# Summing the outer products of linear attention's foreign tiles: on GpSimd and VectorE, or all on TensorE

## The diff under test

For every foreign tile but the first, GpSimd writes the products r = 0 to 4 into five buffers and those of r = 5 to 7 into the buffers that windows 1 to 3 read, and adds nothing. VectorE adds nothing for them. TensorE multiplies r = 0 to 4 by `tri` and r = 5 to 7 by `before`, all added up in PSUM: 16 matmuls of 512 columns where there were 4. GpSimd begins the products of a tile when window 0 of the tile before is done. In the first foreign tile `upto` stays, and `rest` goes: 8 matmuls for 6.

```diff
-        rest = c2.take(KV)
+        spare_room = c2.take(KV)
         single = [c2.take(KV), sb("single_b", [P, KV])[:]]
+        first_products = [upto[0], upto[1], spare_room, single[0], single[1]]
...
+        def placed(t, r):
+            if t == NO:
+                return r - EARLY + 1
+            return LATE + BLOCK * (t - NO - 1) + r + 1
...
             def turned_outers(t):
                 n = t - NO
-                ge(pool, s("window_ps"), 2 * (CH * (t - 2) + 1) if n >= 2 else 0)
-                acc = upto[t % 2]
-                link(outer(t, 0, acc))
                 if n == 0:
+                    link(outer(t, 0, upto[t % 2]))
                     early_outer(EARLY - 1)
                     weights_low(2)
                     pool.wait_ge(s("sel_done"), 1)
-                ge(pool, s("upto_done"), n)
-                for r in range(1, EARLY) if n else ():
-                    link(outer(t, r, single[0]))
-                    link(pl.tensor_tensor(acc, acc, single[0], ALU.add))
-                for r in range(EARLY, BLOCK - WANT + 1):
-                    outer(t, r, single_at(r)).then_inc(s("place_done"), 1)
+                    for r in range(EARLY, BLOCK - WANT + 1):
+                        outer(t, r, single_at(r)).then_inc(s("place_done"), 1)
+                else:
+                    pool.wait_ge(s("window_ps"), 2 * (CH * (t - 1) + 1))
+                    for r in range(BLOCK - WANT + 1):
+                        outer(t, r, first_products[r]).then_inc(s("place_done"), 1)
...
                 if t >= NO + 2:
-                    act.wait_ge(s("place_done"), LATE * (t - NO - 1))
+                    act.wait_ge(s("place_done"), placed(t - 2, BLOCK - 1))
...
-                    pe.wait_ge(s("upto_done"), t - NO + 1)
-                    for h, at in enumerate(halves):
-                        ge(pe, s("prod_done"), 2 * (g - 1) + h + 1)
-                        mm(bank[:, h, :], tri, upto[t % 2][:, at], start=True, stop=False)
-                    pe.wait_ge(s("rest_done"), t - NO + 1)
-                    later = [rest] if t > NO else [rest, product_at(t, WANT - 1)]
...
+                    if t == NO:
+                        pe.wait_ge(s("upto_done"), 1)
+                    for r in range(1 if t == NO else BLOCK - WANT + 1):
+                        if t > NO:
+                            pe.wait_ge(s("place_done"), placed(t, r))
                         for h, at in enumerate(halves):
-                            t_ = mm(bank[:, h, :], before, products[:, at], start=False, stop=(i == len(later) - 1))
-                            if i == len(later) - 1:
+                            if r == 0:
+                                ge(pe, s("prod_done"), 2 * (g - 1) + h + 1)
+                            mm(bank[:, h, :], tri, (upto[t % 2] if t == NO else first_products[r])[:, at], start=(r == 0), stop=False)
+                    for w in range(1, WANT):
+                        pe.wait_ge(s("place_done"), placed(t, BLOCK - WANT + w))
+                        for h, at in enumerate(halves):
+                            t_ = mm(bank[:, h, :], before, product_at(t, w)[:, at], start=False, stop=(w == WANT - 1))
+                            if w == WANT - 1:
                                 t_.then_inc(s("window_ps"), 1)
...
-                    if t == 1 and c == CH - 1:
-                        sum_rest(NO)
-                    if NO <= t < NF - 1 and c == 1:
-                        sum_upto(t + 1)
-                    if NO <= t < NF - 1 and c == 2:
-                        sum_rest(t + 1)
```

More of the change, by code:

```diff
@@ L1146, in window_sums @@
                 elif c == 0:
-                    pe.wait_ge(s("upto_done"), t - NO + 1)
-                    for h, at in enumerate(halves):
-                        ge(pe, s("prod_done"), 2 * (g - 1) + h + 1)
-                        mm(bank[:, h, :], tri, upto[t % 2][:, at], start=True, stop=False)
-                    pe.wait_ge(s("rest_done"), t - NO + 1)
-                    later = [rest] if t > NO else [rest, product_at(t, WANT - 1)]
-                    for i, products in enumerate(later):
-                        if t == NO and i:
-                            pe.wait_ge(s("place_done"), LATE)
-                        for h, at in enumerate(halves):
-                            t_ = mm(bank[:, h, :], before, products[:, at], start=False, stop=(i == len(later) - 1))
-                            if i == len(later) - 1:
+                    if t == NO:
[3 more added lines that the diff above has]
+                            pe.wait_ge(s("place_done"), placed(t, r))
+                        for h, at in enumerate(halves):
+                            if r == 0:
[6 more added lines that the diff above has]
+                            if w == WANT - 1:
                                 t_.then_inc(s("window_ps"), 1)
@@ L1612, in sum_upto @@
                 more.then_inc(s("upto_done"), 1)
[L1614 to L1625, removed]
             def heads(ap):
```

## The computation

```python
q = softmax(q, axis=-1) * Hs ** (-0.5)                 # 16 heads of width 8
k_exp = jnp.exp(k - jnp.max(k, axis=2, keepdims=True))
k_exp_cumsum = jnp.cumsum(k_exp, axis=2)
kv_outer = jnp.einsum('bhtc,bhtd->bhtcd', k_exp, v)    # an 8x8 outer product per token and head
kv_cumsum = jnp.cumsum(kv_outer, axis=2)               # summed over all tokens up to t
kv = kv_cumsum / (k_exp_cumsum[..., None] + 1e-09)
xo = jnp.einsum('bhtc,bhtcd->bhtd', q, kv)
```

## Where the time went without the edit

| | before |
|---|---|
| time, median of 3 runs | 603.29 us (602.4 to 603.54) |
| profiled execution: its own time as span of the slowest core | 601.4 us |
| TensorE busy | 494.9 us (82%) |
| VectorE busy | 496.2 us (83%) |
| GpSimd busy | 358.3 us (60%) |
| ScalarE busy | 265.0 us (44%) |
| chain that ended last | PE 36%, DVE 36%, issue 16%, ACT 6%, POOL 4% |

### Profiler output for the unedited kernel

The page is one execution under the profiler, slowest core; times in us unless marked ns, Lnnn a source line. Parts: engine busy times, 40 slices in busy tenths (PEclk is TensorE's granted clock), DMA queues, the critical chain, the costliest instruction groups (busy, mean ns, idle before and its releaser), DMA issues.

```text
span 601.4 us, 6866 instructions; the slowest of 8 cores (595.9 to 601.4 us)
## 1 busy us (share of the span) xinstructions
PE 494.9 (82%) x2126; PEld 333.3 (55%) x2126; DVE 496.2 (83%) x672; ACT 265.0 (44%) x438; POOL 358.3 (60%) x322
## 2 busy tenths in 40 slices
PE   5787778558575949487999999989889998989697
PEld 3454446335243525244776777666657655756475
DVE  0699899999999999999668977878778688888743
ACT  0353415133231515133354556545245743535796
POOL 3349779995929687772045666747756643656100
PEclk8989888779688988979999999989899997989999
DMA  8610101001010100010000000000000000000001
GB/s 232 222 36 1 35 2 36 0 0 36 1 35 0 36 0 2 1 35 1 0 1 1 1 1 2 1 0 2 1 2 0 1 1 1 1 2 0 0 2 35
DMA packets 3076, 11.45 MB, mean 19 GB/s; under 512 B 416, under 2 KB 1008, under 8 KB 2784
## 3 DMA queue, kind: packets, MB, share of 16 engines
q1 hardware_dynamic: 2448, 9.84, 5.3%
q0 software_dynamic: 304, 0.51, 0.4%
q10 hardware_dynamic: 288, 0.66, 0.4%
HBM read 10.49 MB, written 0.52 MB: 18 GB/s over the span
## 4 chain that ended last, share of the span: by engine, by line
PE 36%; DVE 36%; issue 16%; ACT 6%; POOL 4%; DMA 1%; DVEq 0%; ACTq 0%; POOLq 0%
PE bank L1314 6%; PE bank L1315 5%; PE bank L1316 5%; DVE work L1594 3%; DVE x L1619 3%; DVE work L1657 3%; DVE work L1896 3%; DVE prod_b L1675 2%; DVE work L1905 2%; PE bank L1171 2%; PE bank L1345 2%; POOL h_lo L614 2%; DVE work L1651 2%; DVE work L1675 2%; DVE work L1576 2%
## 5 line engine op out<-in xcount | busy, mean ns | idle before, releaser
L614 POOL TENSOR_TENSOR h_lo<-work,h_hi 128x512 fp32r<-128x512 f32 x81 | 105.3, 1302 | 111.3 <-ACT h_hi L863 102.7
L937 ACT ACTIVATE work<-bank,vec 128x512 f32<-128x512 f32 x81 | 55.8, 688 | 88.3 <-PE bank L1316 87.9
L1896 DVE SCALAR_TENSOR_TENSOR work<-bank,vec,work 128x512 f32<-128x512 f32 x81 | 60.8, 750 | 28.8 <-ACT work L937 18.4
L1314 PE MATMUL bank<-t_hi,w_lo 128*128 128x512 f32 x162 | 79.9, 493 | 0.6 <-ACT work L854 0.6
L516 POOL TENSOR_TENSOR x<-work 128x1024 f32<-128x1024 f32 x26 | 57.6, 2216 | 33.4 <-ACT work L693 19.3
L1315 PE MATMUL bank<-t_lo,w_hi 128*128 128x512 f32 x162 | 65.9, 407 | 0.0
L1316 PE MATMUL bank<-t_hi,w_hi 128*128 128x512 f32 x162 | 65.7, 405 | 0.0
L516 POOL TENSOR_TENSOR work<-work 128x1024 f32<-128x1024 f32 x23 | 51.7, 2268 | 18.4 <-ACT work L693 11.4
L1905 DVE TENSOR_TENSOR work<-work,bank 128x512 f32<-128x512 f32 x72 | 49.5, 688 | 15.2 <-PE bank L1345 11.8
L863 ACT ACTIVATE h_hi<-work 128x512 fp32r<-128x512 f32 x81 | 50.6, 625 | 22.6 <-DVE work L1905 13.0
L1151 PE MATMUL bank<-x,shape_c 128*128 128x512 f32 x28 | 22.6, 954 | 34.6 <-DVE prod_b L1675 34.6
(11 more groups left out here) (327 smaller groups left out, 1193.2 us busy)
## 6 DMA issues: line engine op xcount, KB each, us to landing
xT<-in_keys_x SPq DMA_DIRECT2D x8, 512.0 KB, 3.7
x<-in_token_x SPq DMA_DIRECT2D x1, 1792.0 KB, 21.9
x<-in_w_moe SPq DMA_DIRECT2D x1, 1728.0 KB, 16.7
x<-in_token_x SPq DMA_DIRECT2D x1, 512.0 KB, 10.9
tern_w<-in_tern_w SPq DMA_DIRECT2D x1, 512.0 KB, 3.3
out<-work SPq DMA_DIRECT2D x4, 128.0 KB, 2.1
w_l<-in_w_l SPq DMA_DIRECT2D x1, 458.0 KB, 21.7
shape_c<-in_shape_c ACTq DMA_DIRECT2D x1, 384.0 KB, 11.5
```

What stands on the lines that cost most here:

```text
L614: pl.tensor_tensor(h_lo[v % DEEP][:], hid[v % DEEP], h_hi[v % DEEP][:].bitcast(F32), ALU.subtract).then_inc(s("h_lo_done"), 1)
L937: a.activation(silu[v % DEEP], bank[:, v % 2, :], ACT.Silu, bias=vcol("b1", u) if u < PAIRS else vcol("sb1")).then_inc(s("silu_done"), 1)
L1314: mm(to, w_lo[:, blk, :], hi, start=start, stop=False)
L1896: v_.scalar_tensor_tensor(upb[v % DEEP], bank[:, 2 + v % 2, :], vcol("b3", u) if u < PAIRS else vcol("sb3"), silu[v % DEEP], ALU.add, ALU. ...
```

## Measured

The kernel now needs 0.86% less time.

The changed kernel takes 597.78 us (median of 4 runs, 596.92 to 598.44) against 602.98 us before: a ratio of 0.9914 with a 95% interval of 0.9896 to 0.9932, so 5.2 us faster. In some executions, of whatever kernel, two or four of the cores have a lower granted clock and take some per cent longer; ratios and intervals leave out the executions that this made clearly longer. The profiled execution has a span of 595.3 us, against 601.4 us before.

A forecast was written before the change was run, and what follows sets the result against it. It took VectorE, busy 29.3 of 30 us, to pace the foreign tiles. Per tile minus 5.6 us of adds plus 8.5 of wait, 17 us over six tiles, less 1 (first tile) and 5 (bias): 614 us, range 597 to 626.

The forecast's parts named there:

- a cost on TensorE: First window of each foreign tile after the first: 16 matmuls for 4, about 11 us more TensorE work per tile.
- a gain on VectorE: Foreign tiles after the first: four adds, 8.9 us per tile, leave VectorE, but only 5.6 us counted as shortening the tile.
- 8.5 us of new wait: First window of six foreign tiles: VectorE waits some 8.5 us per tile for the matmuls, where it hardly waited before.
- the splitting of the down bias: 5 us of VectorE work after 163.95 us, now done while TensorE sums: minus 5 us.
- about 14: First window of such a tile: 16 matmuls at 0.86 to 0.94 us each take about 14 us.
- The full clock: First window, before at half clock (3.75 us for four records against 1.88): full clock expected, TensorE hardly idle ahead of it.
- its term for the running sum: Second window: VectorE's two adds, 3.3 us per tile, come free where they bring little, since the waits run through TensorE.
- VectorE's two adds for the sum of r = 5 to 7: Six foreign tiles: adds of 2.78 and 2.86 us leave VectorE, minus 5.6 us per tile.
- a net 1 us in the first foreign tile: First foreign tile: one add of 2.8 us fewer, two matmuls more, minus 1 us.
- The rival named: TensorE's part in the second window shrinks too, all 8.9 us return, wait below 8 us: 593 us; faster given 0.2.

## Review

### Why the prediction was wrong

The prediction was 614 us (597 to 626), slower; measured were 597.8 us, 5.2 us faster than before. It set a cost on TensorE against a gain on VectorE. The cost was near what came; the gain was counted too small by about 20 us, and so the direction came out wrong.

**The main cause of the outcome.** Before, VectorE set the pace of the foreign tiles, and all that was taken from it, or that slowed it, shortened the kernel: with all the adds of these tiles left out and nothing put in their place the kernel took 553.2 us, 49.6 us less. The change then gives nearly all of that back, because the first window of six tiles now is 16 matmuls in a row, for which VectorE waits. The times from the first window of one tile to that of the next (the tile's interval) show both parts in one measure: 210.5 us for the stage before, 159.4 us with all the adds left out, 204.4 us after the change, that is 51.1 us gained and 45.0 us given back. The 5 to 6 us that are left are the difference of two large numbers.

**The cost was forecast well.** The prediction had 8.5 us of new wait in each of six tiles less 5 us for the splitting of the down bias, which would hide in the wait: 46 us. Measured are 45.0 us as above; with the 16 matmuls put into the old kernel and all adds kept, the kernel became 52.2 us slower, so the price depends on what else is there. VectorE waits 8.15 us in a steady tile, and its product comes 13.25 us after the first matmul (forecast "about 14"); in the last tile, which was not told apart, the wait is 11.89 us. The bias splitting vanished as said: tile 4's interval was 35.42 us between neighbours of 32.16 and 31.65, and after the change all are 31.2. The full clock came too (1.00 from 120 to 260 us).

**The step that failed is the gain, in its term for the running sum.** The prediction counted VectorE's two adds for the sum of r = 5 to 7, 5.6 us in each of six tiles, and a net 1 us in the first foreign tile: about 35 us. VectorE's other two adds, 3.3 us per tile for the running sum of r = 0 to 4, it put at nothing: they "come free where they bring little", because the chain of waits ran through TensorE in the second window. That was read from one tile, tile 4, in which TensorE's matmuls for the next window and VectorE's adds ended within 0.2 us of each other. In the chain of waits of the kernel before (start, length, what), VectorE's adds (L1609) stood ahead of its product (L1675) in tile 3, the first of the two cuts here, and TensorE's matmuls (L1112, L1171) in tile 4, the second:

```profile
142.29 1.15 DVE x L1609
...
144.61 1.28 DVE work L1675 x2
```

```profile
177.62 0.64 PE bank L1112 x4
178.26 1.73 PE bank L1171 x4
```

With these two adds alone left out the kernel took 582.3 to 591.5 us in four executions, against 602.7 (ratio 0.9707, 0.9619 to 0.9795), and the stage, read on one core, was 19.2 us shorter: 6.4 us in the interval of the first foreign tile (tile 2), where the adds took 2.96 and 2.86 us, and 2.3 to 2.7 us in each of the next five, for adds of 1.22 and 1.21 us. Tile 4 lost 2.66 us like the others. The engine that is busy 29 of 30 us can wait for a matmul here and there, but the time taken from it comes back in full. With the 3.3 us counted, the prediction's own prices give 8.9 us in six tiles, 53 us; VectorE's 24 adds (four for each of six tiles) add up to 51.3 us in the trace, and with all adds gone the stage lost 51.1 us.

Two further points of the prediction were incomplete but did not move its sum:

- It took means over all tiles (1.77 and 1.50 us for the adds to the running sum), which mix two prices. Where GpSimd works without a pause beside them, in the first foreign tile's interval, the four adds took 2.96, 2.86, 3.30 and 2.86 us, 12.0 us in all, and that interval shrank by 15.0 us, from 41.04 to 26.03 us. The sum over six tiles is right all the same (6 times 3.3 us, against 19.2 measured); what the means hide is where the gain falls.
- It dismissed GpSimd's own adds since GpSimd "is not what the tile waits for". With these alone left out the kernel took 592.0 us, 10.7 us less (ratio 0.9813, 0.9779 to 0.9847), though VectorE's instructions were all still there. They reached the path through VectorE: a VectorE add that meets a GpSimd instruction ends about 1.1 us after it, 3.30 us in place of 1.22. But the traced durations of VectorE's adds already hold that stretching, so counting it once more beside them would count it twice.

**The rival named was half right.** It had all 8.9 us per tile coming back and the wait below 8 us, for 593 us; the gain did come back in full, the wait was 8.15 us, and the result lies 5 us from it. A faster kernel had been given a chance of 0.2.

**What the clock did.** The mean granted clock rose from about 0.92 to 0.97, which looks like a cause. With matmuls on zeros put in TensorE's idle time the clock rose in the old kernel (0.94 to 0.95), and it took about 2 us more, not less (ratio 1.0028); in a tile where the clock stayed up from the idle time through the second window the interval was 31.64 us, against 31.62 before. So a higher clock alone brought nothing while VectorE set the pace. It matters once TensorE sets the pace: with 16 matmuls and all adds kept, the row began after 6.80 us of idle time and took 15.2 us to VectorE's product, against 13.25 us in the changed kernel, and that kernel took 655.0 us. The two halves measured apart, 49.6 us faster and 52.2 us slower, add up to 2.6 us slower, while the whole change is 5.2 us faster. So, as far as one run of each half can tell, the sign of the result rests on both together: relieving VectorE also takes away the idle time behind which TensorE had run at the lower clock.

### What to carry to other kernels

When work moves from the engine that sets the pace to another, count everything that is taken from the first engine in full, even where a wait in one tile points to another engine (here 51.3 us of adds, 51.1 us gained); then price the new work as a wait only for the part that the first engine can't fill with its own work. Look as well for what a third engine does to the first one's durations, and do not count it twice. Read durations tile by tile: here the same add had two prices, 1.2 and 3.3 us, and a mean hides where each falls. A gain and a cost measured apart need not add up: here their sum missed the change by 7.8 us, more than the change brought. And treat the first and the last tile apart: here the steady tiles changed by less than 1 us, the first interval won 15.0 us and the last two lost 14.9.

### What the runs showed of the hardware

- A VectorE add of 128x1024 float32 from two SBUF inputs took 1.22 us alone and 1.73 to 3.30 us where it began while a GpSimd instruction ran, and then it ended about 1.1 us after that one. A product of a PSUM and an SBUF operand, 128x512, took 0.66 to 0.69 us in the kernel before, beside GpSimd or not. GpSimd's add was stretched as well, from 2.35 us at its shortest to 4.21 us.
- A float32 matmul of 128x512 took 0.86 us at the higher clock, in two records, and 16 of them with their operands in eight buffers stood in a row with no gap, from 205.11 to 219.08 us in the changed kernel.
- With matmuls on zeros ahead of the first window, the granted clock was 1.00 in it and fell after it, to 0.61 from 130 to 138 us; 16 records of 128x128 matmuls there took 3.62 us in place of 1.95.
- In the changed kernel with the sum of r = 5 to 7 back on VectorE, one of the four slower cores had a granted clock of 0.83 from 120 to 260 us where a core of the other four had 1.00, and its steady tiles took 32.5 us in place of 27.8; this was seen in one run and not tested further.
